# A graph-attention kernel: the scores' comparison with d as a per-partition scalar, and six graphs' statistics on ScalarE

### What is the reference?

```python
# x: (32, 256, 384); adj: (32, 256, 256)
h = einsum('bnd,ade->bane', feat_in, W)
th = tanh(h)
s, d = einsum(th, w_src), einsum(th, w_dst)          # per node and head
attn = s + swapaxes(d, 2, 3)                         # 256 x 256 for each head
attn = where(attn >= 0, attn, 0.2 * attn)
attn = softmax(where(~adj, -999.0, attn))
feat_out = elu(einsum('banm,bame->bane', attn, h) + b)
gate = sigmoid(feat_in @ H_w.T + H_b)
out = gate * feat_out + (1 - gate) * feat_in
x = layernorm(x + out)      # mean and variance over the 384 columns
```

### Which lines change?

The broadcast matmuls now put only s on all 128 partitions, one matmul of 256 columns per head and a pair of heads to a PSUM buffer (`broadcast_pair`). VectorE compares it, for each of the two tiles of nodes, with -d, a scalar of each partition, which is computed as a third group of columns of the relative scores and copied out of PSUM by ScalarE (`minus_d`). The DMA of d is gone. In the graph-attention steps that normalise an older graph of such a layer (six of them) ScalarE takes the sums and the sums of squares in two accumulating passes over each tile; elsewhere VectorE's statistics stay.

```diff
-        pick = sb("pick", [P, 2, HEADS, N], f16)
+        pick = sb("pick", [P, HEADS, P], f16)
+        STATS_BY_SCALAR = ((0, 0), (2, 0), (2, 1), (2, 2), (2, 3), (3, 0))
...
+        def mean_on_scalar(graph):
+            nc.scalar.wait_ge(y_ready.sem, y_ready.at(graph))
+            for t in range(NT):
+                last = nc.scalar.activation(passed[:, t, :], y[:, t, :], ACT.Identity, scale=-1.0 / C,
+                                            accum_out=minus_mean[:, t:t + 1])
+            last.then_inc(mean_by_scalar, 1)
+        def squares_on_scalar(graph):
+            nc.scalar.wait_ge(mean_by_scalar, stats_count(graph))
+            for t in range(NT):
+                last = nc.scalar.activation(passed[:, t, :], y[:, t, :], ACT.Square, bias=minus_mean[:, t:t + 1],
+                                            accum_out=sum_squares[:, t:t + 1])
+            last.then_inc(squares_by_scalar, 1)
         def add_eps(graph):
+            if by_scalar(graph):
+                nc.vector.wait_ge(squares_by_scalar, stats_count(graph))
+                nc.vector.tensor_scalar(var_eps[:, :], sum_squares[:, :], 1.0 / C, eps, ALU.mult, ALU.add)\
+                    .then_inc(veps_ready.sem, 1)
...
-        def flatten_d(sp, g):
...
-                def broadcast_scores(g, h):
...
+                def broadcast_pair(g, j):
+                    if j == 0:
                         pe.wait_ge(parts_ready.sem, parts_ready.at(g))
-                        pe.wait_ge(d_rows_ready.of(g), d_rows_ready.at(g))
-                    if h >= 2:
-                        pe.wait_ge(w_ready.sem, w_ready.at(g, h - 1))
+                    if j >= 2:
+                        pe.wait_ge(w_ready.sem, w_ready.at(g, 2 * j - 2))
...
-                    for m in range(NT):
-                        last = nc.tensor.matmul(ps_b[:, h % 2, m * N:(m + 1) * N], pick[:, g.p, h, m * P:(m + 1) * P],
+                    for i in range(2):
+                        last = nc.tensor.matmul(ps_b[:, j % 2, i * N:(i + 1) * N], pick[:, 2 * j + i, :],
                                                 s_parts[:, g.p, :], start=True, stop=True)
...
                     act.wait_ge(sd_ready.sem, sd_ready.at(g))
+                    nc.scalar.activation(minus_d[:, g.p], sd_ps[:, :, 2 * HEADS:3 * HEADS], ACT.Copy)\
+                        .then_inc(minus_d_ready.sem, 1)
...
                         seed_gate(n)
+                    done = is_gat(b) and is_gat(older) and by_scalar(older)
+                    if done:
+                        mean_on_scalar(older)
+                    if exists(n):
                         keep_sd_hi(n)
                         if n.layer == 0:
                             negate_adj(n)
+                    if done:
+                        squares_on_scalar(older)
                     if is_gat(b):
                         exp_z(b)
...
-                    nc.vector.scalar_tensor_tensor(
-                        w_att[:, h % NW], ps_b[:, h % 2, :].rearrange("p (m n) -> p m n", m=NT), 0.0, maskT[:, g.s],
-                        op0=ALU.is_lt, op1=ALU.mult).then_inc(w_ready.sem, 1)
+                    for m in range(NT):
+                        last = nc.vector.scalar_tensor_tensor(
+                            w_att[:, h % NW, m], ps_b[:, h // 2 % 2, h % 2 * N:(h % 2 + 1) * N], minus_d[:, g.p, m, h:h + 1],
+                            maskT[:, g.s, m], op0=ALU.is_lt, op1=ALU.mult)
+                    last.then_inc(w_ready.sem, 1)
...
-                    if done:
+                    if done and not by_scalar(done):
                         normalise_rows(done)
```

More of the change, by code:

```diff
@@ L113, in residual_graph_layers @@
         w_lo = sb("w_lo", [P, SLOTS, KC, C], f16)
-        consts = sb("consts", [P, P + KC * HEADS + HEADS + ROWS + 2 * HEADS])
+        consts = sb("consts", [P, P + KC * HEADS + HEADS + ROWS + 3 * HEADS])
         ident = consts[:, 0:P]
@@ L119, in residual_graph_layers @@
         row_of = consts[:, P + KC * HEADS + HEADS:P + KC * HEADS + HEADS + ROWS]
[L120 to L123, removed]
-        pick = sb("pick", [P, 2, HEADS, N], f16)
+        sd_of = consts[:, P + KC * HEADS + HEADS + ROWS:P + KC * HEADS + HEADS + ROWS + 3 * HEADS]
+        picks = sb("picks", [P, 3 * HEADS + ROWS * N], f16)
+        pick_sd = picks[:, 0:3 * HEADS]
+        pick_row = picks[:, 3 * HEADS:3 * HEADS + ROWS * N].rearrange("p (w n) -> p w n", w=ROWS)
+        pick = sb("pick", [P, HEADS, P], f16)
         pick_max = sb("pick_max", [2 * HEADS, NT, 2 * HEADS])
@@ L148, in residual_graph_layers @@
         sd_max = sb("sd_max", [2 * HEADS, 1])
-        max_mat = sb("max_mat", [P, NT, 2 * HEADS])
+        max_mat = sb("max_mat", [P, NT, 3 * HEADS])
+        minus_d = sb("minus_d", [P, 2, NT, HEADS])
         s_parts = sb("s_parts", [P, 2, N], f16)
@@ L164, in residual_graph_layers @@
         stats = sb("stats", [P, NT, 6])
+        minus_mean = sb("minus_mean", [P, NT])
+        sum_squares = sb("sum_squares", [P, NT])
+        passed = sb("passed", [P, NT, C], f16)
         mean_var = sb("mean_var", [P, NT, 2])
@@ L214, in residual_graph_layers @@
         y_ready = Signal(sem("y_ready"), B, range(LAYERS))
-        stats_ready = Signal(sem("stats_ready"), B, range(LAYERS))
-        mv_ready = Signal(sem("mv_ready"), B, range(LAYERS))
+        stats_ready, mv_ready = sem("stats_ready"), sem("mv_ready")
+        mean_by_scalar, squares_by_scalar = sem("mean_by_scalar"), sem("squares_by_scalar")
+        STATS_BY_SCALAR = ((0, 0), (2, 0), (2, 1), (2, 2), (2, 3), (3, 0))
         veps_ready = Signal(sem("veps_ready"), B, range(LAYERS))
@@ L236, in residual_graph_layers @@
         picks_ready = sem("picks_ready")
-        pick_copied = [sem("pick_copied0"), sem("pick_copied1")]
+        pick_copied = sem("pick_copied")
         ones_ready = sem("ones_ready")
@@ L261, in transpose_tiles, with stats_count, by_scalar, vector_count @@
             return last
+        def stats_count(g):
+            return sum(key <= (g.layer, g.s) for key in STATS_BY_SCALAR)
+        def by_scalar(g):
+            return (g.layer, g.s) in STATS_BY_SCALAR
+        def vector_count(g):
+            return g.layer * B + g.s + 1 - stats_count(g)
         def normalise_stats(graph, rows):
@@ L267, in normalise_stats @@
                 last = nc.vector.bn_stats(stats[:, t, :], rows[:, t, :])
-            last.then_inc(stats_ready.sem, 1)
+            last.then_inc(stats_ready, 1)
         def settle(graph):
-            nc.vector.wait_ge(stats_ready.sem, stats_ready.at(graph))
+            nc.vector.wait_ge(stats_ready, vector_count(graph))
             nc.vector.memset(settled[:, :], 0.0)
@@ L278, in normalise_moments @@
                 last = nc.vector.bn_aggr(mean_var[:, t, :], stats[:, t, :])
-            last.then_inc(mv_ready.sem, 1)
-        def add_eps(graph):
-            nc.vector.wait_ge(mv_ready.sem, mv_ready.at(graph))
-            nc.vector.tensor_scalar(var_eps[:, :], mean_var[:, :, 1], EPS / 4 if graph.layer in GATS else EPS, None,
-                                    ALU.add).then_inc(veps_ready.sem, 1)
+            last.then_inc(mv_ready, 1)
+        def mean_on_scalar(graph):
[10 more added lines that the diff above has]
+            last.then_inc(squares_by_scalar, 1)
+        def add_eps(graph):
+            eps = EPS / 4 if graph.layer in GATS else EPS
+            if by_scalar(graph):
+                nc.vector.wait_ge(squares_by_scalar, stats_count(graph))
+                nc.vector.tensor_scalar(var_eps[:, :], sum_squares[:, :], 1.0 / C, eps, ALU.mult, ALU.add)\
+                    .then_inc(veps_ready.sem, 1)
+            else:
+                nc.vector.wait_ge(mv_ready, vector_count(graph))
+                nc.vector.tensor_scalar(var_eps[:, :], mean_var[:, :, 1], eps, None, ALU.add).then_inc(veps_ready.sem, 1)
         def normalise_rstd(graph):
@@ L295, in normalise_shift @@
             nc.vector.wait_ge(rstd_ready.sem, rstd_ready.at(graph))
-            nc.vector.scalar_tensor_tensor(shift[:, :], mean_var[:, :, 0], -1.0, rstd[:, :], op0=ALU.mult,
-                                           op1=ALU.mult).then_inc(shift_ready.sem, 1)
+            if by_scalar(graph):
+                nc.vector.tensor_tensor(shift[:, :], minus_mean[:, :], rstd[:, :], ALU.mult).then_inc(shift_ready.sem, 1)
+            else:
+                nc.vector.scalar_tensor_tensor(shift[:, :], mean_var[:, :, 0], -1.0, rstd[:, :], op0=ALU.mult,
+                                               op1=ALU.mult).then_inc(shift_ready.sem, 1)
         def normalise_apply(graph):
@@ L319, in residual_graph_layers @@
         sums = ps_o[:, :, 0:HALF * 2 * EV].rearrange("p t (h r e) -> p t h r e", r=2, e=EV)
-        sd_ps = t_flat[:, 0:NT * 2 * HEADS].rearrange("p (t c) -> p t c", t=NT)
+        sd_ps = t_flat[:, 0:NT * 3 * HEADS].rearrange("p (t c) -> p t c", t=NT)
         sdT_ps = t_flat[:, KC * N:(KC + 1) * N]
@@ L334, in residual_graph_layers @@
```

(84 more changed lines are left out.)

2 lines of the change are left out of this document (removed).

### Where does the old version spend its time?

How to read it: one execution, slowest core, us unless ns; L and a number is a source line. 1 busy time by engine, 2 the same in 40 slices (tenths; PEclk the granted TensorE clock), 3 DMA queues, 4 the chain that set the end, 5 groups by cost and what they waited for, 6 DMA issues and landing times.

```text
span 358.7 us, 8453 instructions; the slowest of 8 cores (352.3 to 358.7 us)
## 1 busy us (share of the span) xinstructions
PE 306.0 (85%) x3350; PEld 235.5 (66%) x3350; DVE 274.6 (77%) x610; ACT 205.9 (57%) x345; POOL 198.7 (55%) x172
## 2 busy tenths in 40 slices
PE   4878989888987879989888698899999999995650
PEld 4656777667775667777556466677777777774540
DVE  0764878976987698795967555688898989899695
ACT  2455786654527786857476464558656566665202
POOL 4638778779420850230201404669978695959871
PEclk9999999989999999999999999999999999999565
DMA  7328400040000000000000300000000000001002
GB/s 169 102 75 227 143 5 3 1 134 2 2 1 2 0 3 2 3 2 0 2 0 4 134 0 3 2 1 2 3 3 4 1 3 4 3 5 42 23 22 88
DMA packets 9846, 10.96 MB, mean 31 GB/s; under 512 B 3242, under 2 KB 9680, under 8 KB 9808
## 3 DMA queue, kind: packets, MB, share of 16 engines
q1 hardware_dynamic: 8704, 8.87, 8.5%
q10 hardware_dynamic: 1104, 1.57, 1.5%
HBM read 8.71 MB, written 1.57 MB: 29 GB/s over the span
## 4 chain that ended last, share of the span: by engine, by line
PE 41%; DVE 19%; issue 14%; POOL 12%; ACT 10%; DMA 3%; POOLq 0%; DVEq 0%; SPq 0%; ACTq 0%
PE ps_h L730 6%; PE ps_h L856 5%; PE ps_t L706 4%; PE ps_o L772 4%; POOL buf_b L2014 3%; POOL buf_d L1965 3%; PE ps_b L745 3%; PE ps_t L259 3%; POOL buf_b L2007 3%; DVE probsT L1669 2%; DVE buf_a L1547 2%; PE ps_o L762 2%; DMA x<-in_x 2%; PE ps_h L251 2%; PE ps_b L916 2%
## 5 line engine op out<-in xcount | busy, mean ns | idle before, releaser
L1547 DVE SCALAR_TENSOR_TENSOR buf_a<-ps_b,maskT 128x512 f16<-128x512 f32 x144 | 95.5, 680 | 22.2 <-PE ps_b L745 21.4
L772 PE MATMUL ps_o<-buf_b,buf_a 128*128 128x66 f16 x1152 | 58.1, 196 | 2.7 <-DVE buf_a L1547 2.6
L745 PE MATMUL ps_b<-s_parts,pick 128*128 128x256 f16 x288 | 56.2, 279 | 3.5 <-DMA pick<-s_parts 2.1
L772 PEld LDWEIGHTS ps_o<-buf_b,buf_a 128*128 128x128 f16 x1152 | 52.9, 99 | 8.9 <-DVE buf_a L1547 3.5
L290 POOL TENSOR_TENSOR rstd<-var_eps,minus_half 128x2 f32<-128x2 f32 x15 | 10.8, 717 | 70.4 <-DVE var_eps L284 70.3
L745 PEld LDWEIGHTS ps_b<-s_parts,pick 128*128 128x128 f16 x288 | 25.0, 99 | 14.2 <-issue 2.8
L510 POOL TENSOR_TENSOR w_lo<-w_stage,w_hi 128x384 f16<-128x384 f32 x24 | 22.7, 975 | 20.9 <-ACT w_stage L501 20.9
L251 PE MATMUL ps_h<-w_hi,x_hi 128*128 128x384 f16 x96 | 31.5, 329 | 2.2 <-DVE x_lo L1520 1.6
L252 PE MATMUL ps_h<-w_lo,x_hi 128*128 128x384 f16 x96 | 31.5, 328 | 0.0
L253 PE MATMUL ps_h<-w_hi,x_lo 128*128 128x384 f16 x96 | 31.3, 326 | 0.0
L762 PE MATMUL ps_o<-buf_b,neg_adj 128*128 128x198 f16 x192 | 22.4, 261 | 6.8 <-POOL buf_b L2014 3.7
(11 more groups left out here) (158 smaller groups left out, 837.4 us busy)
## 6 DMA issues: line engine op xcount, KB each, us to landing
out_x<-x SPq DMA_DIRECT2D x8, 192.0 KB, 1.9
x<-in_x SPq DMA_DIRECT2D x3, 384.0 KB, 7.0
w_stage<-in_L_gnn_W SPq DMA_DIRECT2D x2, 576.0 KB, 4.6
w_stage<-in_L_gnn_H_w SPq DMA_DIRECT2D x2, 576.0 KB, 5.8
w_stage<-in_L_gnn_W ACTq DMA_DIRECT2D x3, 192.0 KB, 6.7
w_stage<-in_L_gnn_H_w ACTq DMA_DIRECT2D x1, 576.0 KB, 9.3
w_stage<-in_L_gnn_Wq SPq DMA_DIRECT2D x1, 576.0 KB, 5.3
w_stage<-in_L_gnn_Wk SPq DMA_DIRECT2D x1, 576.0 KB, 7.7
```

Of the source, the lines that this page charges most:

```text
L745: last = nc.tensor.matmul(ps_b[:, h % 2, m * N:(m + 1) * N], pick[:, g.p, h, m * P:(m + 1) * P], s_parts[:, g.p, :], start=True, stop=True)
L772: last = nc.tensor.matmul(sums[:, t, h % HALF].rearrange("p r e -> p (r e)"), w_att[:, h % NW, m, t * P:(t + 1) * P], vals[g.p][:, r, m, h ...
L1547: nc.vector.scalar_tensor_tensor(w_att[:, h % NW], ps_b[:, h % 2, :].rearrange("p (m n) -> p m n", m=NT), 0.0, maskT[:, g.s], op0=ALU.is_l ...
```

### What were the times without the change?

| what | value |
|---|---|
| time, median of 3 runs | 358.9 us |
| profiled execution: its own time / span of its slowest core | 360.3 / 358.7 us |
| busy, share of span: PE, DVE, ACT, POOL | 85%, 77%, 57%, 55% |
| chain that ended last, by engine: PE, DVE, issue, POOL, ACT | 41%, 19%, 14%, 12%, 10% |
| busy in 240 to 300 us: PE, DVE, POOL, ACT | 58.85, 53.40, 50.45, 38.85 us of 60 |
| busy in 330 to 358.7 us: PE, DVE, POOL | 11.51, 21.13, 17.61 us of 28.7 |
| comparisons on VectorE: number, idle time before them | 144, 22.2 us |
| broadcast matmuls: number, idle time before them | 288, 3.5 us |

### What was expected?

TensorE, VectorE and a ring of waits were all taken as close to 16.8 us per graph; 359 - 8 + 5.5 + 1 = 357.5, set to 356.5 us as the wait may partly hide, range 349 to 364.

### Did it help?

New time over old: 1.0107, so slower.

The changed kernel takes 362.98 us (median of 4 runs, 362.56 to 363.25) against 358.87 us for the kernel before on the same chip. The ratio, like every ratio and mean here taken over the fast executions (one of the kernel before, in a slower state of the chip, took 390.75 us), is 1.0107, with a 95% interval of 1.0066 to 1.0148: slower by about 1.1%. The profiled execution took 362.56 us; the span of its slowest core is 360.8 us.

A forecast was written before the change was run, and what follows sets the result against it.

The forecast's parts named there:

- the ring: Last graph-attention layers: broadcast relief does not count in the ring of waits, which comes about 1.1 us later in five steps: 5.5 us back.
- the wait for the squares: VectorE's add of eps, done at 284.99 us before, would wait for ScalarE's squares, ending near 286.4 us, delaying the next relative scores.
- ScalarE's four passes: Around ScalarE's copy of s, where it idles only 0.94 us: four passes at about 0.7 us each.
- the tail: End of the kernel, bounded by VectorE: loses 1 us.
- where TensorE alone sets the pace (layer 0, the first graphs after attention) the relief counts: Fewer broadcast matmuls save 1.3 us per graph over about 5 graphs, and 2 us at the start: some 8 us.
- the comparison: On VectorE, one pass of 512 columns becomes two of 256: 0.05 to 0.1 us more per head, about 1 us per graph.

### Why the prediction went wrong on the direction

The forecast was 356.5 us, a little faster than before, within 349 to 364. The kernel took 362.98 us against 358.87: inside the range, on the other side.

**The main cause of the slowdown** is the order of VectorE's instructions, not the amount of its work. In six steps (a step is one graph of a graph-attention layer) VectorE waits for ScalarE's squares (0.78 us idle in the last layers) before it makes the matrix of maxima (`max_mat`). TensorE needs that matrix for the next graph's relative scores, and on it hangs a ring of waits through GpSimd, ScalarE, TensorE and VectorE that each graph must pass in turn. Five such steps in a row went from 84.67 to 90.11 us on core 2 of the profiled executions, and the one in layer 0 from 16.94 to 18.49. With the addition of eps moved behind the matrix, and the shift that hangs on it behind the next comparisons, the five steps took 86.01 us and the kernel 357.29 us, 0.7% under the kernel before. With the statistics moved to ScalarE and nothing else changed it took 361.59 us, 0.5% over it, although VectorE had less to do.

**Right: the ring, but its size by luck.** The prediction said that the relief of TensorE counts for nothing there, and that the wait for the squares makes the matrix about 1.1 us later in five steps, 5.5 us in all. Measured, the matrix came 1.04 us later and the five steps cost 5.44 us. Two errors cancel in that. ScalarE's four passes were put at 0.7 us each and took 0.5 to 0.65, so that the wait was worth 0.82 us a step; the longer comparison that stands between the wait and the matrix, 0.21 us more, was not counted there. With eps moved, 4.1 us of the 5.44 went away. What is left was not taken apart by a run; new in that run's chain are ScalarE's copy of -d (0.08 us a step) and the wider relative scores (0.44 instead of 0.34 us). The forecast missed a sixth such step, in layer 0, which cost 1.55 us.

**Right by chance: the tail.** 1 us was put down to VectorE's longer comparisons there, and on core 2 the tail grew from 37.8 to 38.8 us. But on the two cores whose division there took 2.32 us and not 4.1 it was 38.0 us, and two of the other runs split in the same way. So some 0.2 us is the work, and 0.7 to 0.8 us a collision (last section) for which the sum had no term.

**The step that failed: "where TensorE alone sets the pace (layer 0, the first graphs after attention) the relief counts ... some 8 us".** On core 2 it was worth 1.9 us, all of it in the two steps behind attention (23.32 + 15.59 us became 21.71 + 15.27). Part of that is not the relief: in the first of the two TensorE had waited for the DMA of d, which is gone. The wait was 0.75 us on core 2 and 0.65 to 2.11 on the eight cores; what each of the two is worth was not measured.

```profile
192.29 0.38 PE L745 MATMUL ps_b<-s_parts,pick 128*128 128x256 f16 x2 [0.75 <-DMA pick<-s_parts]
```

Two steps of layer 0 went from 31.61 to 31.89 us and the start from 21.7 to 21.8, where no broadcast had waited for that DMA. The chain of waits of the slowest core runs over TensorE in layer 0 before, piece after piece, and over GpSimd in the same stretch after:

```profile
56.82 0.49 PE ps_h L730 x3
57.31 0.71 PE ps_o L762 x8
```

```profile
56.99 1.81 POOL buf_d L1977
```

So the ring runs there too, in steps of nearly the same length (17.2 and 16.9 us before, against 16.8 to 17.1 in the last layers), and from 39.7 to 47.6 us both chains lie on ScalarE. VectorE was not what held these two steps up: with the comparison made with a constant they took 31.54 us. That the ring held them up is read from the chains; no run tested it.

**Mis-sized: the comparison.** Two of 256 columns were put at 0.05 to 0.1 us more per head than one of 512. Back to back they cost 0.18 us more: 0.06 from halving, as estimated, and 0.12 from the operand that is a scalar per partition, for which the sum had no term. Over 12 heads that is 2.2 us of VectorE per graph, not 1. When the comparison was made with a constant instead, which leaves d out of the mask, one execution took 358.5 us, and its eight cores 355.1 us on average instead of 359.4. Of that 4.3 us the five steps gave 1.2 and the tail 0.8; the rest is spread over the other stretches. So the scalar operand is the second cause, as far as one execution shows.

**What the slowest core hides.** Core 2 lost 7.6 us (352.3 to 359.9), the eight cores on average 3.6 (355.7 to 359.4), the kernel 4.1. VectorE and GpSimd collide on some cores and not on others (last section), and the two profiles met this in different places. In layer 0 three cores of the kernel before, the slowest among them, lost 2.5 us to it, and none of the kernel after; in the tail six cores of the kernel after lost 0.7 to 0.8 us, and none before. In layer 0 the long division came on one to three cores in each of the four other runs' profiles. The time is that of the slowest core, so it mixes what the change costs with where the collisions fall; how often each kernel meets them was not measured.

### What carries over to other kernels?

When several engines and a ring of waits are all close to the period, price a change against each of them: the chain names one, and relieving it uncovers the next. Before a side task (here a statistic that nobody needs soon) goes to another engine, look at where its result is read: a wait in an in-order queue holds up everything behind it, and moving the reader behind the instruction that the others wait for turned 1.1% slower into 0.7% faster. Swapping an engine's constant operand for a per-partition scalar, or halving its instructions, has a price per instruction that is best read from back-to-back stretches in the trace. Before a difference of one core is put down to the change, the same stretch is compared on the other cores: the tail's 1 us was mostly a collision.

### What did the runs show of the hardware?

A per-partition scalar from SBUF makes a VectorE comparison with a PSUM input of 256 columns 0.06 us longer than a constant (0.391 against 0.331 us back to back). From 512 and 256 columns against a constant (0.60 and 0.331 us) the cost is estimated at 1.05 ns per column and 0.06 us per instruction. The Trainium skill, page "Perfetto Trace Analysis", section "Optimizing Scalar/DVE Operations", puts the overhead of a VectorE instruction on PSUM at about 125 ns; the 0.06 us of this trace is half of that, and the measurement decides.

An accumulating pass of ScalarE is two instructions: 384 columns took 0.52 us with the scale and 0.60 us with the square, each followed by a read of the accumulator of 0.18 to 0.20 us, which mostly overlaps, so that in the chain of waits two passes take 1.03 and 1.30 us. From the timeline of the kernel after:

```profile
262.80 0.52 ACT L302 ACTIVATE passed<-y 128x384 f16<-128x384 f32 x1
263.21 0.20 ACT L302 ACTIVATION_READ_ACCUMULATOR passed<-y 128x1 f32 x1
...
264.11 0.60 ACT L310 ACTIVATE passed<-y,minus_mean 128x384 f16<-128x384 f32 x1
```

The collision: in layer 0 VectorE's division, with two SBUF inputs, starts some 0.5 us before three subtractions of GpSimd, while an earlier addition of GpSimd (`y`) still runs. Where GpSimd does nothing beside it the division takes 0.95 us. On five cores of the kernel before the division takes 1.40 us and the three subtractions 3.4; on cores 3, 6 and 7 it takes 4.02 us and they take 2.65. In each case one of the two engines stands still for the other: either the division goes next, or it waits for all three. Of cores 4 and 6 of the kernel before, VectorE and GpSimd:

```profile
64.61 1.85 POOL L1979 TENSOR_TENSOR y<-buf_d,x 128x768 f32<-128x768 f32 x1
...
65.87 1.40 DVE L1579 TENSOR_TENSOR buf_d<-buf_e,rden 128x768 f32<-128x768 f32 x1
...
66.41 3.39 POOL L510 TENSOR_TENSOR w_lo<-w_stage,w_hi 128x384 f16<-128x384 f32 x3
```

```profile
66.31 4.02 DVE L1579 TENSOR_TENSOR buf_d<-buf_e,rden 128x768 f32<-128x768 f32 x1
...
66.86 2.65 POOL L510 TENSOR_TENSOR w_lo<-w_stage,w_hi 128x384 f16<-128x384 f32 x3
```

The Trainium skill, page "SBUF — State Buffer", section "Who interferes with whom", says that the two engines share a pair of ports that one instruction holds whole while the other blocks, and that the order of issue decides who. That one of the two stands still agrees with the trace. Which of them goes next cannot be told from the starts in the profile: on all eight cores the division's row starts before those of the three subtractions, and on three it still went last and took 2.6 us longer than on the others.
